# The last column of an attention block, finished half by half, with six dummy matmuls ahead of its last product

### What is the reference?

```python
def reference(x, msa_mask, ln_w, ln_b, wq, wk, wv, wg, bg, wo, bo):
    m = group_norm(x, G=32)                  # statistics over all rows and columns; x is 1 x 256 x 256 x 256, f32
    m_norm = layer_norm(m) * ln_w + ln_b     # over the 256 channels
    q, k, v = (to_heads(m_norm @ w.T) for w in (wq, wk, wv))     # b, column, head, row, 32
    gate = sigmoid(to_heads(m_norm @ wg.T + bg))
    logits = einsum('bihqd,bihkd->bihqk', q, k) / sqrt(32)       # masked with -1e9
    o = einsum('bihqk,bihkd->bihqd', softmax(logits), v)
    o = merge_heads(o * gate) @ wo.T + bo
    return x + transpose(o)                  # the mask also zeroes q, k, v and gate
```

### What was edited?

Half 0 and half 1 of the last column each get their own gate, normalisation, high copy (ScalarE), low part (GpSimd in place of VectorE) and six of the twelve matmuls. The gate is multiplied into the weighted sum (from a PSUM bank of each half's own) before the reciprocal is, not after. The two row blocks of the output go to two PSUM banks and are drained and stored one by one. Six dummy matmuls, whose result is not used, stand behind the output product of the column before. The second key sums go to bank 0 instead of bank 6 and lose a wait.

```diff
+        last_sums = (psum[:, 5, 0:S], psum[:, 0, 0:S])      # was (bank 5, bank 6)
+        last_o = (psum[:, 4, 0:S], psum[:, 3, 0:S])
+        last_out = (psum[:, 1, 0:C], psum[:, 2, 0:C])
...
 SyncE
-            for i in range(2):
-                sp.wait_ge(s_drained["out"], 2 * PAIRS - 1 + i)
-                sp.dma_start(out_cols[:, :, 2 * PAIRS - 2 + i, :], xb[:, 1, :, i, :]).then_inc(s_stored[1], 16)
+            sp.wait_ge(s_drained["out"], 2 * PAIRS - 1)
+            sp.dma_start(out_cols[:, :, 2 * PAIRS - 2, :], xb[:, 1, :, 0, :]).then_inc(s_stored[1], 16)
+            for q in range(NQ):
+                sp.wait_ge(s_last_drained, q + 1)
+                sp.dma_start(out_cols[:, q, 2 * PAIRS - 1, :], xb[:, 1, q, 1, :]).then_inc(s_stored[1], 16)
...
 GpSimd
+            for m in range(NM):
+                pool.wait_ge(s_og_hi, LAST + 1 + m)
+                nc.gpsimd.tensor_tensor(ogt[1][1][:, m, :], og_raw[:, m, :], ogt[1][0][:, m, :].bitcast(F32), ALU.subtract)\
+                         .then_inc(s_og_lo, 1)
...
 ScalarE
-            og_hi(LAST, 1)
+            for m in range(NM):
+                act.wait_ge(s_og, LAST + 1 + m)
+                nc.scalar.activation(ogt[1][0][:, m, :], og_raw[:, m, :], ACT.Copy).then_inc(s_og_hi, 1)
...
 VectorE
-            for m in range(NM):
-                if m == 0:
-                    dve.wait_ge(s_og, LAST - 1)
                 dve.wait_ge(s_sums, LAST + 1 + m)
                 nc.vector.reciprocal(rsum_all[:, 1, m, :], last_sums[m]).then_inc(s_rsum_all, 1)
...
-                nc.vector.scalar_tensor_tensor(og_raw[:, m, :], gt[1][:, m, S:2 * S], 1.0, rsum_all[:, 1, m, :],
-                                               ALU.add, ALU.mult).then_inc(s_og_raw, 1)
-            dve.wait_ge(s_o, LAST + 1)
-            dve.wait_ge(s_og_raw, LAST + 2)
-            dve.wait_ge(s_og_lo, LAST)
-            nc.vector.tensor_tensor(og[:, :, :], og_raw[:, :, :], o_psum.rearrange("p (m q) -> p m q", m=NM), ALU.mult)\
-                     .then_inc(s_og, 1)
+                nc.vector.scalar_tensor_tensor(og_raw[:, m, :], gt[1][:, m, S:2 * S], 1.0, last_o[m],
+                                               ALU.add, ALU.mult).then_inc(s_og_raw, 1)
+            def last_normalise(m):
+                dve.wait_ge(s_rsum_all, m + 1)
+                dve.wait_ge(s_og_raw, LAST + 1 + m)
+                nc.vector.tensor_tensor(og_raw[:, m, :], og_raw[:, m, :], rsum_all[:, 1, m, :], ALU.mult).then_inc(s_og, 1)
+            dve.wait_ge(s_og, LAST - 1)
+            last_reciprocal(0)
+            dve.wait_ge(s_og, LAST)
+            last_gate(0)
+            last_normalise(0)
+            last_gate(1)
+            last_reciprocal(1)
+            last_normalise(1)
             drain("out", 0, PAIRS - 1, 1)
-            dve.wait_ge(s_og_hi, LAST + 1)
-            nc.vector.tensor_tensor(ogt[1][1][:, :, :], og[:, :, :], ogt[1][0][:, :, :].bitcast(F32), ALU.subtract)\
-                     .then_inc(s_og_lo, 1)
-            drain("out", 1, PAIRS - 1, 1)
+            for q in range(NQ):
+                dve.wait_ge(s_last_filled, q + 1)
+                nc.vector.scalar_tensor_tensor(xb[:, 1, q, 1, :], last_out[q], keep[:, q, LAST:LAST + 1], xb[:, 1, q, 1, :],
+                                               ALU.mult, ALU.add).then_inc(s_last_drained, 1)
...
 TensorE
             run_job("out", 0, PAIRS, -1, 0)
-            run_job("out", 1, PAIRS, -1, 0)
+            pe.wait_ge(s_drained["out"], 2 * PAIRS - 2)
+            for _ in range(6):
+                nc.tensor.matmul(psum[:, 6, 0:HD], w_hi["q"][:, 0, 0:P], w_hi["q"][:, 0, :], start=True, stop=True)
+            for m in range(NM):
+                pe.wait_ge(s_og_lo, LAST + 1 + m)
+                for q in range(NQ):
+                    for i, (a, b) in enumerate(PASSES):
+                        w = (w_hi, w_lo)[b]["o"]
+                        last = nc.tensor.matmul(last_out[q], ogt[1][a][:, m, q * P:(q + 1) * P], w[:, m, :],
+                                                start=(m == 0 and i == 0), stop=(m == 1 and i == 2))
+                    if m == 1:
+                        last.then_inc(s_last_filled, 1)
```

More of the change, by code:

```diff
@@ L193, in build_msa @@
         neg_max = psum[:, 5, P:P + NQ * NH].rearrange("p (q h) -> p q h", q=NQ)
-        last_sums = (psum[:, 5, 0:S], psum[:, 6, 0:S])
+        last_sums = (psum[:, 5, 0:S], psum[:, 0, 0:S])
+        last_o = (psum[:, 4, 0:S], psum[:, 3, 0:S])
+        last_out = (psum[:, 1, 0:C], psum[:, 2, 0:C])
         job_psum = [psum[:, bank, :] for bank in (6, 7, 0, 1, 2, 3)]
@@ L259, in build_msa @@
         s_o = sem("s_o")
+        s_last_o = sem("s_last_o")
+        s_last_filled = sem("s_last_filled")
+        s_last_drained = sem("s_last_drained")
         s_sums = sem("s_sums")
@@ L421, in _ @@
             store_out(PAIRS - 2, 0)
-            for i in range(2):
-                sp.wait_ge(s_drained["out"], 2 * PAIRS - 1 + i)
-                sp.dma_start(out_cols[:, :, 2 * PAIRS - 2 + i, :], xb[:, 1, :, i, :]).then_inc(s_stored[1], 16)
+            sp.wait_ge(s_drained["out"], 2 * PAIRS - 1)
[3 more added lines that the diff above has]
+                sp.dma_start(out_cols[:, q, 2 * PAIRS - 1, :], xb[:, 1, q, 1, :]).then_inc(s_stored[1], 16)
             sp.wait_ge(s_stored[0], 16 * (PAIRS // 2))
-            sp.wait_ge(s_stored[1], 16 * (PAIRS // 2 + 1))
+            sp.wait_ge(s_stored[1], 16 * (PAIRS // 2 + 2))
         @block.gpsimd
@@ L981, in _, with last_reciprocal, last_gate @@
             dve.wait_ge(s_drained["g"], 2 * PAIRS)
-            for m in range(NM):
-                if m == 0:
-                    dve.wait_ge(s_og, LAST - 1)
+            def last_reciprocal(m):
                 dve.wait_ge(s_sums, LAST + 1 + m)
                 nc.vector.reciprocal(rsum_all[:, 1, m, :], last_sums[m]).then_inc(s_rsum_all, 1)
+            def last_gate(m):
                 if m == 0:
-                    dve.wait_ge(s_og, LAST)
-                dve.wait_ge(s_rsum_all, m + 1)
-                nc.vector.scalar_tensor_tensor(og_raw[:, m, :], gt[1][:, m, S:2 * S], 1.0, rsum_all[:, 1, m, :],
-                                               ALU.add, ALU.mult).then_inc(s_og_raw, 1)
@@ L993, in _ @@
-            dve.wait_ge(s_o, LAST + 1)
-            dve.wait_ge(s_og_raw, LAST + 2)
-            dve.wait_ge(s_og_lo, LAST)
-            nc.vector.tensor_tensor(og[:, :, :], og_raw[:, :, :], o_psum.rearrange("p (m q) -> p m q", m=NM), ALU.mult)\
-                     .then_inc(s_og, 1)
+                    dve.wait_ge(s_last_o, 1)
+                else:
+                    dve.wait_ge(s_o, LAST + 1)
+                nc.vector.scalar_tensor_tensor(og_raw[:, m, :], gt[1][:, m, S:2 * S], 1.0, last_o[m],
+                                               ALU.add, ALU.mult).then_inc(s_og_raw, 1)
@@ L1181, in run_weighted @@
                         h = m * P + g * HEAD_DIM
-                        last = nc.tensor.matmul(o_psum[32 * g:32 * g + 32, m * S:(m + 1) * S],
+                        o = last_o[m] if c == LAST else o_psum[:, m * S:(m + 1) * S]
+                        last = nc.tensor.matmul(o[32 * g:32 * g + 32, :],
                                                 vt[par][:, col, k, h:h + HEAD_DIM], probs[:, m, k, g, :],
@@ L1186, in run_weighted @@
                     last.then_inc(s_o, 1)
+                elif c == LAST:
+                    last.then_inc(s_last_o, 1)
             def run_sums(c, m):
@@ L1209, in run_last_sums @@
                     pe.wait_ge(s_max_lo, LAST + 1)
-                else:
-                    pe.wait_ge(s_drained["out"], 2 * PAIRS - 2)
                 for k in range(NQ):
```

### What does the profiler show before the change?

One profiled execution on the slowest core, in us unless ns is written; L12 is line 12 of the kernel. 1 busy time (PEld: TensorE's weight loads), 2 busy tenths in 40 slices (PEclk: granted clock), 3 DMA queues, 4 the chain that ended last, 5 costly groups with the idle time before them and its releaser, 6 DMA issues.

```text
span 751.2 us, 16273 instructions; the slowest of 8 cores (736.1 to 751.2 us)
## 1 busy us (share of the span) xinstructions
PE 606.8 (81%) x5029; PEld 518.9 (69%) x5029; DVE 558.5 (74%) x1130; ACT 244.8 (33%) x317; POOL 433.2 (58%) x437
## 2 busy tenths in 40 slices
PE   0184665454568599999999999999999999999885
PEld 0183655344456477888878888888888788788664
DVE  4877777877856557686777978878878788787654
ACT  0000211000002144444445454454454455454332
POOL 2131222211113247776878889889888888875572
PEclk9999999999998688888889999999999999999989
DMA  8999999999923584757658677687686686585621
GB/s 259 345 339 338 326 334 346 330 341 346 344 58 93 122 196 120 178 139 195 154 148 207 162 206 186 170 227 177 161 225 160 183 198 174 155 202 139 185 80 71
DMA packets 65128, 156.22 MB, mean 208 GB/s; under 512 B 10115, under 2 KB 16426, under 8 KB 56842
## 3 DMA queue, kind: packets, MB, share of 16 engines
q1 hardware_dynamic: 59126, 151.44, 70.6%
q10 hardware_dynamic: 5488, 2.56, 1.2%
q0 software_dynamic: 432, 1.18, 0.7%
HBM read 93.82 MB, written 10.47 MB: 139 GB/s over the span
## 4 chain that ended last, share of the span: by engine, by line
PE 46%; SPq 18%; DMA 17%; POOL 5%; DVE 5%; issue 4%; ACT 3%; ACTq 0%; DVEq 0%; POOLq 0%
PE psum L1107 14%; DMA xs<-x_groups 13%; SPq L315 11%; PE psum L1167 7%; PE psum L1144 7%; PE psum L1128 5%; SPq L294 5%; PE psum L1118 4%; PE psum L1182 4%; POOL key_sums L557 3%; PE psum L1198 3%; SPq L302 2%; ACT probs L622 2%; PE psum L1099 2%; DMA rsum_all<-rsum_rows 2%
## 5 line engine op out<-in xcount | busy, mean ns | idle before, releaser
L835 DVE TENSOR_REDUCE psum<-psum 128x2 f32<-128x512 f32 x256 | 165.0, 690 | 61.1 <-PE psum L1144 59.1
L773 DVE BATCH_NORM_STATS2 gn_stats<-xs 128x6 f32<-128x512 f32 x256 | 158.0, 681 | 54.6 <-DMA xs<-x_groups 54.2
L557 POOL TENSOR_TENSOR key_sums<-probs 128x1024 f32<-128x1024 f32 x62 | 148.1, 2388 | 55.0 <-ACT probs L622 54.9
L622 ACT ACTIVATE probs<-psum 128x1024 f32<-128x1024 f32 x128 | 131.1, 1025 | 109.4 <-PE psum L1167 109.3
L1039 PE MATMUL psum<-tile_dev,mean_weight 128*128 128x8 f32 x128 | 36.4, 358 | 76.1 <-POOL tile_square L480 76.1
L1144 PE MATMUL psum<-ks,qs 97*128 97x256 f32 x512 | 90.1, 299 | 9.0 <-DMA ks<-stage_k 6.7
L1144 PEld LDWEIGHTS psum<-ks,qs 97*128 97x128 f32 x512 | 78.8, 202 | 17.5 <-issue 12.5
L1167 PE MATMUL psum<-qs,ks 99*128 99x256 f32 x512 | 86.3, 293 | 3.6 <-ACT probs L622 2.0
L1039 PEld LDWEIGHTS psum<-tile_dev,mean_weight 128*128 128x128 f32 x128 | 32.8, 316 | 80.7 <-issue 80.7
L478 POOL TENSOR_SCALAR tile_dev<-gn_stats,gn_pilot 128x8 f32<-128x8 f32 x64 | 19.8, 309 | 107.4 <-DVE gn_stats L773 94.5
L1167 PEld LDWEIGHTS psum<-qs,ks 99*128 99x128 f32 x512 | 73.6, 201 | 6.0 <-issue 5.6
(11 more groups left out here) (149 smaller groups left out, 1380.7 us busy)
## 6 DMA issues: line engine op xcount, KB each, us to landing
xs<-x_groups SPq DMA_DIRECT2D x64, 1024.0 KB, 28.3
ks<-stage_k SPq DMA_DIRECT2D x189, 128.0 KB, 2.6
qs<-stage_q SPq DMA_DIRECT2D x186, 128.0 KB, 2.5
xt<-x_own SPq DMA_DIRECT2D x16, 512.0 KB, 5.1
xb<-x_own SPq DMA_DIRECT2D x16, 512.0 KB, 4.1
rsum_all<-rsum_rows SPq DMA_DIRECT2D x31, 256.0 KB, 3.3
out<-xb SPq DMA_DIRECT2D x15, 512.0 KB, 3.8
rsum_rows<-rsum ACTq DMA_DIRECT2D x31, 64.0 KB, 2.3
```

The lines of the kernel that those rows point to most:

```text
L557: nc.gpsimd.tensor_tensor(key_sums[:, m, :, :], probs[:, m, 0, :, :], probs[:, m, 1, :, :], ALU.add)\
L622: nc.scalar.activation(probs[:, unit // 2, unit % 2, :, :].rearrange("p g q -> p (g q)"), scores.rearrange("p b n -> p (b n)"), ACT.Exp).t ...
L773: last = nc.vector.bn_stats(gn_stats[:, j, n, :], xs[:, j % STAT_BUFFERS, n * STAT_CHUNK:(n + 1) * STAT_CHUNK])
L835: nc.vector.tensor_reduce(neg_max[:, :, unit + 4 * h], sm_psum[:, h, :].rearrange("p (q k) -> p q k", q=NQ), X, ALU.max, negate=True).then ...
```

### How long did it take before?

| | before |
|---|---|
| median of 3 runs (lowest, highest) | 751.25 us (749.75, 752.31) |
| profiled execution: its own time, span of the slowest core (core 4) | 752.73 us, 751.2 us |
| spans of the 8 cores | 736.1 to 751.2 us |
| mean granted TensorE clock of the cores | 0.944 (core 4) to 0.986 |
| busy over the span: PE, DVE, POOL, ACT | 81%, 74%, 58%, 33% |
| core 4, first of the last column's two reciprocals (DVE) | 736.65 to 738.41 us |
| core 4, last store: issued, issue to landing | 748.2 us, 2.2 us |
| core 4, granted clock in 735 to 744 us, and in 744 to 747.2 us | 1.00, 0.50 |

### What happened to the run time?

New time over old: 0.9958, so close to no change.

| | before | after |
|---|---|---|
| median, 12 runs each (lowest, highest) | 750.34 us (747.83, 752.31) | 746.95 us (745.37, 750.38) |
| ratio, 95% interval | | 0.9958 (0.9944 to 0.9972) |
| profiled execution: own time, slowest core, its span | 752.73 us, core 4, 751.2 us | 750.38 us, core 3, 748.8 us |

By the ratio the kernel is 0.42% faster, 3.2 us of 750.34 (the two medians differ by 3.39); the interval stands for 2.1 to 4.2 us. The cores of one execution differ by 9 to 15 us through the pairs that the change leaves alone, so the gain is read from a stretch that is the same piece of work on every core: from the start of the last column's first 128x256 reciprocal to the end of the core's span. Each number of this table is a median of the 8 cores of the profiled execution, worked out from the starts and durations in the timelines.

What follows compares the result with a forecast made beforehand. The prediction took the last column's unoverlapped single file of VectorE, ScalarE, TensorE and store as the bound where the change acts. Drains 2.65 or 2.15 us earlier, store path unchanged: 751.25 less 2.6 gives 748.7 us, range 746.8 to 750.8.

Steps and rivals of the forecast that it cites:

- the single file of VectorE, ScalarE, TensorE and store: Last column's end, overlapped by nothing: reciprocals of 1.74 us each, product, copy, subtraction, twelve matmuls; last drains end at 748.16.
- half 0's copy, subtraction and six matmuls under the second reciprocal: Last column: moving them there leaves one half of each step behind it; drains end 2.65 or 2.15 us earlier.
- The price of splitting: Before the second reciprocal: normalisation 0 waits for GpSimd, to 739.65, gate 1 to 740.2; that reciprocal ends at 741.95.
- The half steps: Behind the second reciprocal: copy 0.4 us, GpSimd subtraction 0.64, six matmuls to 744.75 or 745.4, drains to 745.5 or 746.0.
- The clock: Last product: TensorE idle 1.4 us, not 3.2, so full clock likelier; drains end at 745.5, at the lower clock 746.0.
- The store: Behind the last drain: the store's path of about 3 us stays, with half the bytes.
- The sum: Whole kernel: 751.25 less 2.6 gives 748.7 us, 0.34% faster; chance of faster by over 0.3%: 0.55.
- The slower end that was named: Steady pairs, left alone, get a lower granted clock on the slowest core, eating the 2.6 us: 753.8 us; slower: 0.07.

### Why was the prediction right, and which of its steps missed?

**The main cause.** The kernel became 0.42% faster (3.2 us, interval 2.1 to 4.2) because the last column's end, which nothing overlapped, is now worked through in two halves: half 0's copy and subtraction run under the second reciprocal, its six matmuls run while half 1 is normalised and copied, and the end waits only for half 1's steps. With the split alone (no dummy matmuls, one store) the stretch from the first reciprocal to the end of the program went from 13.78 to 11.84 us, 1.9 us out of 2.85 for the whole change. About a third to a half of that is TensorE's clock: before, the engine was idle for 1.8 to 3.2 us ahead of the last product and ran it at or near half the clock on seven of eight cores, and half 0's matmuls now stand in that gap. With the split kept but half 0's copy held back until half 1 was ready, 1.3 us came back behind the second reciprocal (5.92 to 7.26 us), about half of it through the clock. The rest is the store: with the two stores of the last column put back into one, 0.8 us came back behind the last drain (2.23 to 3.04 us). These are medians of the 8 cores in one execution of each kernel.

**Step by step.** The forecast named the single file of VectorE, ScalarE, TensorE and store as the bound, and half 0's copy, subtraction and six matmuls under the second reciprocal as the gain. The two runs on the split bear out the gain, with one correction: half 0's six matmuls ran from 742.91 to 743.77 on the slowest core, behind the second reciprocal's end at 742.82, and so on all 8 cores, since the product of the column before and the six dummies came first. It cost nothing, as TensorE then still waited 1.2 us for half 1.

*The price of splitting.* The forecast let the second reciprocal end 0.8 us later, since half 0's gate and normalisation and half 1's gate stand before it. Measured: 0.99 us at the median, 0.63 between the two profiled slowest cores. Part of this is a wait for GpSimd, which the forecast had counted. It varies: the second reciprocal ended 3.96 to 4.67 us behind the first one's start before, and 4.68 to 5.19 after. On core 3 the first normalisation, with two operands in SBUF, took 1.00 us while GpSimd was in its subtraction (739.27 to 740.55), and 0.43 the second time, with GpSimd idle. On core 4 of the same execution GpSimd's subtraction ended 0.2 us behind the normalisation's start, and it took 0.48 us. On both cores it ended 0.28 us behind GpSimd (740.83 and 740.55; 731.96 and 731.68). Timeline of core 4:

```profile
730.40 1.28 POOL L555 TENSOR_TENSOR og_lo<-og,og_hi 128x512 fp32r<-128x512 f32 x1 [0.87 <-ACT og_hi L648]
...
731.01 0.36 DVE L1006 SCALAR_TENSOR_TENSOR og_raw<-gt,psum 128x256 f32<-128x256 f32 x1
731.48 0.48 DVE L1012 TENSOR_TENSOR og_raw<-og_raw,rsum_all 128x256 f32<-128x256 f32 x1
```

The Trainium skill says so (SBUF — State Buffer, section "SBUF: two separate sides"): a VectorE instruction with two inputs in SBUF and a GpSimd instruction that reads SBUF exclude each other for the whole of it. The trace agrees in that the one waits for the other, and it also shows the gate before it, with one operand in PSUM, at 0.36 us (739.36 to 739.72) inside the same GpSimd instruction on core 3.

*The half steps.* Copy 0.42 us (0.4 forecast), subtraction on GpSimd 0.72 (0.64 forecast), last product 0.95 from first to last matmul (0.85 forecast at the full clock). The last drain ended 0.63 us behind the last matmul and not 1.06 (medians), since row block 0 is drained while row block 1's matmuls run; the forecast had 0.75. From the second reciprocal's end to the last drain's end the forecast had 3.55 us at the full clock (741.95 to 745.5); measured on core 3 it was 3.70 (742.82 to 746.52).

*The clock.* The forecast took the full clock as likelier, because TensorE would be idle for 1.4 us before its last product and not for 3.2. The idle time was 1.18 us on core 3 and the clock 1.00 on all cores. It is worth 1.0 us for a product of twelve: with dummy matmuls in the gap of the kernel before, that product took 1.63 us in place of 2.67. But it is mostly the split that holds it, not the six dummies that come with the change: without them the clock stayed full on five cores of eight and the median stretch behind the second reciprocal was 6.00 us against 5.92. The rows tie the clock to what TensorE did before, though not to one idle time: about 1.2 us of it, behind six dummies, left the clock full on all 8 cores; 1.6 to 1.8 us, in the two runs without dummies, on seven cores of thirteen; 1.9 to 2.0 us, with half 0 held back, on one of eight; and 1.8 to 3.2 us, before, on one of eight (one of the three with 1.8 us, core 6). The 3.2 us that the forecast had read held on three cores, with 3.1 on a fourth. The Trainium skill (TensorE: Matmul & The Clock Gate, section "What's actually happening") has the clock follow how busy the engine has been of late; the trace agrees.

*The store.* This is the term that was mis-sized. The forecast kept the store's path behind the last drain at about 3 us, though it noted that only half the bytes were left in it. It went from 2.94 to 2.23 us, 0.7 us less, and back to 3.04 with one store. Nearly all of it lies in SyncE's wait for the last store, 1.7 us on every core before and 1.0 or 1.1 after; the store's own time from issue to landing fell by 0.3 to 0.4 us only, from 2.1 or 2.2 to 1.7 to 1.9, so about half of the 0.7 stays unexplained.

**The sum.** Forecast 2.6 us, with 2.65 worked out for the profiled core at the full clock up to the last drain. Between the two profiled slowest cores that span shrank by 2.68 us (11.51 to 8.83), the medians by 2.1 (10.83 to 8.71); the store adds 0.7. The core that the forecast was worked out on had a costlier end than most (14.55 us from the first reciprocal to the end, median 13.78). So at the median the gain before the store was 0.5 us smaller than forecast and the store's 0.7 larger, and the two nearly cancel; that the 2.6 came so close to the 2.85 of the whole stretch is in part luck. The times give 3.2. The forecast of 748.7 us missed the measured 746.95 by 1.75 us, of which 0.9 is that the kernel before had a median of 750.34 over more runs and not 751.25, and 0.7 the store. The slower end that was named, pairs at a lower clock that eat the gain, did not come in the changed kernel's twelve executions (lowest mean granted clock of a core 0.975). It is real, though: the changed kernel with one store took 743.3 and 745.3 us in two executions where no core was below 0.97, and 752.7 us or more in the others, where two cores or more were at 0.95 or less, more than twice what the change gains.

### What carries over to other kernels?

At the end of a program, where nothing overlaps, split the last piece so that the first part's later steps run under the longest step of the second part, and read the gain as "what now stands behind that step", not as the sum of what was moved. Store the last block in pieces, so that the last store is small: one of half the size took 0.7 us off behind the last drain. Dummy matmuls need a sized gap: 24 of them held the full clock on every core (1.04 us of product at the median), but on three cores they delayed the product that they were to speed by 0.9 to 1.2 us and lost about as much. Real work in the gap held it on five cores of eight with no such delay, and with six dummies besides on all.

### What did the runs show that was not expected?

The clock can fall inside a product: with half 0 held back, and so 2.04 us of idle time between six dummies and the twelve matmuls, TensorE started at the full clock and dropped to half some 0.7 us into it on core 3 (granted clock 0.64 over the 2.36 us). And the tail behind the last drain is not a constant: 2.23 us where the last store has 128 KB, 2.94 to 3.04 where it has 256 KB; of the difference the time from issue to landing explains 0.3 to 0.4.
